# Projecting the block sums of a graph layer in the third stage instead of the last

## The diff under test

In the third stage the block sums are now made transposed, by three matmuls with the sums as the stationary side (`nodes_t`, `kinds_t`), copied by two ScalarE instructions, multiplied there with the output weights by three more matmuls (`project`, one turn later), copied once more and stored as rows of 128 columns instead of 272. The store is made in the turn s-5 instead of s-3. In the fourth stage the transposes and the projections are gone; the gathered rows are kept for all tiles, and VectorE adds a whole chunk at once. The zeroing of `sums` and `firsts` in the second stage shrinks to 128 columns too.

```diff
         q_rows = nc.dram_tensor("q_rows", [TROWS, HD], FP32).ap()
-        sums = nc.dram_tensor("sums", [TROWS, ROW], FP32).ap()
-        firsts = nc.dram_tensor("firsts", [FIRSTS, ROW], FP32).ap()
+        sums = nc.dram_tensor("sums", [TROWS, D], FP32).ap()
+        firsts = nc.dram_tensor("firsts", [FIRSTS, D], FP32).ap()
         window_tab = nc.dram_tensor("window_tab", [FIRSTS], I32).ap()
...
                 act.dma_start(sums[0:nfull * P, :].rearrange("(t p) d -> p t d", p=P),
-                              zero[:, :].unsqueeze(1).to_broadcast([P, nfull, ROW])).then_inc(inits_out, 16)
+                              zero[:, 0:D].unsqueeze(1).to_broadcast([P, nfull, D])).then_inc(inits_out, 16)
                 act.dma_start(q_rows[0:nfull * P, :].rearrange("(t p) d -> p t d", p=P),
-                              zero[:, 0:HD].unsqueeze(1).to_broadcast([P, nfull, HD])).then_inc(inits_out, 16)
+                              zero[:, :].unsqueeze(1).to_broadcast([P, nfull, HD])).then_inc(inits_out, 16)
                 act.dma_start(firsts.rearrange("(t p) d -> p t d", p=P),
-                              zero[:, :].unsqueeze(1).to_broadcast([P, FIRSTS // P, ROW])).then_inc(inits_out, 16)
+                              zero[:, 0:D].unsqueeze(1).to_broadcast([P, FIRSTS // P, D])).then_inc(inits_out, 16)
...
             member = sb("member", [P, 2, P], FP32, c3)
-            summed = sb("summed", [P, 2, ROW], FP32, c3)
+            nodes_t = sb("nodes_t", [P, 2, HD], FP32, c3)
+            kinds_t = sb("kinds_t", [KINDS, 2, P], FP32, c3)
+            rows = sb("rows", [P, 2, D], FP32, c3)
             zero_c = sb("zero_c", [P, 1], FP32, c3)
...
             pb = c3.enter_context(nc.psum_tensor("pb", [P, 512], FP32))
+            py = c3.enter_context(nc.psum_tensor("py", [P, 512], FP32))
             pq = c3.enter_context(nc.psum_tensor("pq", [P, 2, 512], FP32))
...
-                    sp.wait_ge(summed_copied, s + 1)
+                    sp.wait_ge(rows_ready, s + 1)
                     sp.sem_inc(pass_sp, 1)
...
                     at = sp.value_load(window_at[0:1, bass.ds(s, 1)], min_val=0, max_val=NT * P)
-                    sp.dma_start(sums[bass.ds(at + 1, P), :], summed[:, k % 2, :]).then_inc(sums_out, 16)
-                    sp.dma_start(firsts[bass.ds(s, 1), :].rearrange("s (a b) -> s a b", a=16),
-                                 summed[P - 1:P, k % 2, :].rearrange("p (a b) -> p a b", a=16)).then_inc(sums_out, 16)
+                    sp.dma_start(sums[bass.ds(at + 1, P), :], rows[:, k % 2, :]).then_inc(sums_out, 16)
+                    sp.dma_start(firsts[bass.ds(s, 1), :].rearrange("s (a b) -> s a b", a=8),
+                                 rows[P - 1:P, k % 2, :].rearrange("p (a b) -> p a b", a=8)).then_inc(sums_out, 16)
...
                         load_q(s + 3, (k + 3) % UNROLL)
-                    if has(s - 3):
-                        store(s - 3, (k - 3) % UNROLL)
+                    if has(s - 5):
+                        store(s - 5, (k - 5) % UNROLL)
                     if has(s - 1):
...
                     if late(s, 2):
+                        act.wait_ge(projected, s - 1)
+                    act.activation(nodes_t[:, k % 2, :], pb[:, 0:HD], ACT.Copy)
+                    act.activation(kinds_t[:, k % 2, :], pb[0:KINDS, HD:HD + P], ACT.Copy).then_inc(summed_copied, 1)
+
+                def copy_rows(s, k):
+                    act.wait_ge(projected, s + 1)
+                    if late(s, 2):
                         act.wait_ge(sums_out, 32 * s - 32)
-                    act.activation(summed[:, k % 2, 0:HD + KINDS], pb[:, 0:HD + KINDS], ACT.Copy).then_inc(summed_copied, 1)
+                    act.activation(rows[:, k % 2, :], py[:, 0:D], ACT.Copy).then_inc(rows_ready, 1)
...
                         copy_sums(s - 3, (k - 3) % UNROLL)
+                    if has(s - 4):
+                        copy_rows(s - 4, (k - 4) % UNROLL)
                     if has(s):
...
-                act.wait_ge(zero_c_set, 2)
+                act.wait_ge(zero_c_set, 1)
                 for par in range(2):
...
                         pe.sem_inc(pass_pe, 1)
-                    pe.matmul(pb[:, 0:HD + KINDS], member[:, k % 2, :], mt[:, k % 2, :], start=True, stop=True).then_inc(blocks_summed, 1)
+                    for c in range(2):
+                        pe.matmul(pb[:, c * P:(c + 1) * P], mt[:, k % 2, c * P:(c + 1) * P], member[:, k % 2, :], start=True, stop=True)
+                    pe.matmul(pb[0:KINDS, HD:HD + P], mt[:, k % 2, HD:], member[:, k % 2, :], start=True, stop=True).then_inc(blocks_summed, 1)
+
+                def project(s, k):
+                    pe.wait_ge(summed_copied, s + 1)
+                    pe.sem_inc(pass_pe, 1)
+                    if late(s, 1):
+                        pe.wait_ge(rows_ready, s)
+                        pe.sem_inc(pass_pe, 1)
+                    for c in range(2):
+                        pe.matmul(py[:, 0:D], nodes_t[:, k % 2, c * P:(c + 1) * P], wot[:, c, :], start=(c == 0), stop=False)
+                    pe.matmul(py[:, 0:D], kinds_t[:, k % 2, :], kindw[:, :], start=False, stop=True).then_inc(projected, 1)
...
                         take_q(a, c, s + 2)
+                    if has(s - 4):
+                        project(s - 4, (k - 4) % UNROLL)
                     if has(s - 2):
...
                     gp.wait_ge(firsts_added, 16 * (h + 1))
-                for t in range(NT):
-                    if t >= MS:
-                        gp.wait_ge(ms_turned, t - MS + 1)
-                    gp.indirect_dma_start(out=ms[:, t % MS, :], out_offset=None, in_=sums,
-                                          in_offset=bass.IndirectOffsetOnAxis(ap=node_row[:, t:t + 1].bitcast(U32), axis=0),
-                                          bounds_check=TROWS - 1, oob_is_err=False).then_inc(ms_in[t % MS], 16)
+                for c in range(CHUNKS):
+                    for t in range(edge[c], edge[c + 1]):
+                        gp.indirect_dma_start(out=ms[:, t, :], out_offset=None, in_=sums,
+                                              in_offset=bass.IndirectOffsetOnAxis(ap=node_row[:, t:t + 1].bitcast(U32), axis=0),
+                                              bounds_check=TROWS - 1, oob_is_err=False).then_inc(ms_in[c], 16)
...
             def _(pe):
-                def turn(t, r, uses_r, first):
-                    k = r % 2
-                    pe.wait_ge(ms_in[r], 16 * uses_r)
-                    if not first:
-                        pe.wait_ge(mst_copied, t - 1)
-                    for c in range(2):
-                        pe.transpose(pt4[:, k, c * P:(c + 1) * P], ms[:, r, c * P:(c + 1) * P], ident[:, :])
-                    pe.transpose(pt4[0:KINDS, k, HD:HD + P], ms[:, r, HD:HD + KINDS], ident[:, :]).then_inc(ms_turned, 1)
-
-                def project(t, k, first):
-                    pe.wait_ge(mst_copied, t + 1)
-                    if not first:
-                        pe.wait_ge(x_added, t - 1)
-                    for c in range(2):
-                        pe.matmul(py4[:, k, 0:D], mst[:, k, c * P:(c + 1) * P], wot[:, c, :], start=(c == 0), stop=False)
-                    pe.matmul(py4[:, k, 0:D], kst[:, k, :], kindw[:, :], start=False, stop=True).then_inc(out_done, 1)
-
                 pe.wait_ge(firsts_in, 16)
                 for h in range(2):
-                    last = pe.matmul(pf4[:, h, 0:ROW], first_same[:, h, :], ft[:, h, :], start=True, stop=True)
+                    last = pe.matmul(pf4[:, h, 0:D], first_same[:, h, :], ft[:, h, :], start=True, stop=True)
                 last.then_inc(firsts_summed, 1)
-                turn(0, 0, 1, True)
-                for t in range(MS):
-                    turn(t + 1, (t + 1) % MS, (t + 1) // MS + 1, t < 1)
-                    project(t, t % 2, t < 2)
-                with pe.Fori(1, NT // MS) as i:
-                    for r in range(MS):
-                        turn(MS * i + r + 1, (r + 1) % MS, i + 1 + (r + 1) // MS, False)
-                        project(MS * i + r, r % 2, False)
-                project(NT - 1, 0, False)
...
                 act.wait_ge(firsts_summed, 1)
-                act.activation(fs[:, :, :], pf4[:, :, 0:ROW], ACT.Copy).then_inc(firsts_copied, 1)
-                for t in range(NT):
-                    act.wait_ge(ms_turned, t + 1)
-                    if t >= 2:
-                        act.wait_ge(out_done, t - 1)
-                    act.activation(mst[:, t % 2, :], pt4[:, t % 2, 0:HD], ACT.Copy)
-                    act.activation(kst[:, t % 2, :], pt4[0:KINDS, t % 2, HD:HD + P], ACT.Copy).then_inc(mst_copied, 1)
-                    for c in range(CHUNKS):
-                        tiles = slice(edge[c], edge[c + 1])
-                        if c in after(t, 4):
-                            act.wait_ge(centred, c + 1)
-                            act.activation(sq[:, tiles, :], xs[:, tiles, :], ACT.Square).then_inc(squared, 1)
```

(67 more changed lines are left out.)

## The computation

```python
Q = (x @ Wq.T + bq).reshape(-1, 8, 32)      # K, V likewise; x is [6250, 128]
scores = jnp.einsum('ehd,egd->ehg', Q[src], K[tgt]) * scale
attn = jax.nn.softmax(scores, axis=-1)
msg = jnp.einsum('ehg,egd->ehd', attn, V[tgt]).reshape(-1, 256)
msg = msg + edge_emb[edge_types]
out_e = msg @ Wo.T + bo                      # Wo is [128, 256]
messages = jax.ops.segment_sum(out_e, src, num_segments=6250)
out = layernorm(x + messages)                # over the 128 features, eps 1e-5
```

## The kernel as it stood

| | |
|---|---|
| time, median of 3 (lowest to highest) | 3711.94 us (3703.98 to 3721.81) |
| profiled execution: time, span | 3720.57 us, 3718.8 us |
| busy: PE, PEld, DVE, ACT, POOL | 63%, 53%, 73%, 48%, 57% |
| mean granted TensorE clock | 0.801 |
| granted clock, 2000 to 2100 us (third stage) | 0.83 |
| granted clock, 3600 to 3719 us (fourth stage) | 0.50 |
| transfers | 679.84 MB, mean 183 GB/s |

### Its profile

One profiled execution on the slowest core, in us unless ns is written; L12 is line 12 of the kernel. 1 busy time (PEld: TensorE's weight loads), 2 busy tenths in 40 slices (PEclk: granted clock), 3 DMA queues, 4 the chain that ended last, 5 costly groups with the idle time before them and its releaser, 6 DMA issues. The chain is left out here.

```text
span 3718.8 us, 131752 instructions
## 1 busy us (share of the span) xinstructions
PE 2355.0 (63%) x49505; PEld 1975.4 (53%) x49505; DVE 2732.7 (73%) x4322; ACT 1790.7 (48%) x5250; POOL 2111.0 (57%) x2028
## 2 busy tenths in 40 slices
PE   8947301366666666666666666666666676667768
PEld 7923201355555555555555555555555565556646
DVE  8899998577777676777677776767677776678823
ACT  0012300455555565556555655556555555566612
POOL 0013200577666776676666766677667766677723
PEclk9999755687788887788788887778888878788865
DMA  1063100588888888888788888788888888864432
GB/s 36 0 213 114 67 0 0 170 247 239 224 227 231 237 234 224 229 230 238 224 230 231 242 228 229 219 241 235 226 230 231 237 230 224 224 137 84 83 90 80
DMA packets 397471, 679.84 MB, mean 183 GB/s; under 512 B 127779, under 2 KB 253522, under 8 KB 396780
## 3 DMA queue, kind: packets, MB, share of 16 engines
q0 software_dynamic: 158048, 423.44, 41.3%
q1 hardware_dynamic: 225500, 234.22, 22.8%
q10 hardware_dynamic: 13360, 14.07, 1.1%
HBM read 566.02 MB, written 71.54 MB: 171 GB/s over the span
## 5 line engine op out<-in xcount | busy, mean ns | idle before, releaser
L822 POOL DMA_INDIRECT kv<-kv_tab,slot_idx x1912 | 1983.9, 1038 | 1116.6 <-issue 565.5
L915 PE MATMUL po<-ad,kv 128*32 128x128 f32 x30592 | 1212.8, 333 | 702.1 <-DMA ad<-at 696.8
L915 PEld LDWEIGHTS po<-ad,kv 128*32 128x32 f32 x30592 | 1150.6, 137 | 801.3 <-issue 800.0
L858 ACT ACTIVATE ex<-sx 32x128 f32<-32x128 f32 x3824 | 1175.5, 307 | 451.0 <-DVE sx L1044 405.3
L843 ACT ACTIVATE qd<-qt 32x256 f32<-32x256 f32 x956 | 395.8, 414 | 565.4 <-DVE qt L978 390.9
L985 DVE STREAM_TRANSPOSE kt<-kv 128x1024 f32<-128x1024 f32 x478 | 564.9, 1220 | 0.0
L899 PE MATMUL ps<-kt,qd 128*32 128x64 f32 x15296 | 388.1, 230 | 228.9 <-issue 143.7
L899 PEld LDWEIGHTS ps<-kt,qd 128*32 128x32 f32 x15296 | 314.7, 115 | 295.3 <-issue 283.5
L1053 DVE TENSOR_TENSOR at<-ex,rm 128x512 f32<-128x512 f32 x478 | 309.0, 687 | 172.3 <-DMA ad<-at 171.4
L996 DVE STREAM_TRANSPOSE mt<-po 128x256 f32<-128x256 f32 x239 | 105.5, 442 | 427.1 <-PE po L915 401.7
L1029 DVE STREAM_TRANSPOSE sx<-ps 128x512 f32<-128x512 f32 x239 | 168.1, 703 | 163.8 <-PE ps L899 157.9
(11 more groups left out here) (182 smaller groups left out, 1741.7 us busy)
## 6 DMA issues: line engine op xcount, KB each, us to landing
ad<-at SPq DMA_DIRECT2D x1912, 64.0 KB
sums<-summed SPq DMA_DIRECT2D x239, 136.0 KB
kv<-kv_tab,slot_idx POOLq DMA_INDIRECT x1912
q_win<-q_rows SPq DMA_DIRECT2D x239, 128.0 KB
pos_row<-head_pos SPq DMA_DIRECT2D x239, 64.0 KB
kv_tab<-qkv SPq DMA_DIRECT2D x49, 256.0 KB, 2.0
sums<-zero ACTq DMA_DIRECT2D x1, 6936.0 KB, 21.8
q_rows<-zero ACTq DMA_DIRECT2D x1, 6528.0 KB, 38.5
```

Of the source, the lines that this page charges most:

```text
L822: gp.indirect_dma_start(out=kv[:, r, j, :], out_offset=None, in_=kv_tab, in_offset=bass.IndirectOffsetOnAxis(ap=slot_idx[:, k, j:j + 1].bi ...
L858: last = act.activation(ex[32 * q:32 * q + 32, k % 2, :, :, :].rearrange("p (f i) g h -> p i f g h", i=BT)[:, x], sx[32 * x:32 * x + 32, k ...
L915: last = pe.matmul(po[32 * x:32 * x + 32, k % 2, P * half:P * half + P], kv[:, k % RING, j, HD + g * DH:HD + (g + 1) * DH], ad[:, k % 2, : ...
```

## Forecast, written ahead of the run

TensorE was taken to bound the last stage, and transfers the third only in part. From 3712 us, less 53 for the last stage, plus 3 for the drain, less 15 for the store: 3647 us, range 3580 to 3705.

## Timing with the edit

New time over old: 0.9848, so faster.

| | before | after |
|---|---|---|
| median (lowest to highest) | 3716.88 us (3703.98 to 3726.87) | 3658.35 us (3658.04 to 3663.92) |
| ratio, 95% interval | | 0.9848 (0.9814 to 0.9882) |
| profiled span | 3718.8 us | 3656.6 us |
| mean granted clock | 0.801 | 0.838 |

A forecast was written before the change was run, and what follows sets the result against it.

The forecast's parts named there:

- The fourth stage: Last stage, first gather to end: gathers 1.38 us apart replace TensorE's 2.4 us tile steps, 81 us instead of 134, 53 less.
- The drain: End of the third stage: it becomes longer and gives back about 3 us.
- TensorE's added work lies inside its wait: Third stage: twelve matmul instructions for two add 1.2 us a supertile, inside a 3 us wait for the spread attention weights.
- ScalarE's copies lie in its slack: Third stage: two more copies of 0.25 to 0.3 us, sums 1 us later; 1.7 us idle before exponentials just holds.
- The danger that it named: Third stage: exponentials and VectorE pushed 0.3 us or more a supertile, 72 us, ending at 3734 us; slower given 0.10.
- The narrower store: Third stage: 72 KB less stored a supertile, 0.3 us each if transfers alone bound it; counted as 15 us over 239.

## Looking back

### Why the prediction was right, and where it was off

The prediction was a sum: 53 us less in the fourth stage, 3 more in the drain of the third, 15 less there for the smaller store, TensorE's and ScalarE's added work at nothing. The main cause of the measured outcome is the fourth stage. There TensorE transposed and projected tile after tile in steps of 2.4 us; with that gone the stage runs at the pace of GpSimd's gathers, 1.30 us apart, and lasts 83.8 instead of 134.3 us from its first gather. With the fourth stage alone replaced, and the third stage's sums left unprojected, the kernel took 3663.2 us against 3719.1: 56 of the 58.5 us that the whole change gave (3658.4 against 3716.9). The trace of that run places 51 us in the fourth stage; the rest is within the scatter of the third, in which two executions of one program differed by 7 us.

- **The fourth stage, forecast 53 us less: right.** Measured are 50.5 us from the first gather on, and 3.2 us before it, in the exchange of the rows that windows share. The forecast of 81 us from the first gather on was made of 66 us of gathers, 3 to land and 12 for the rest; it came to 70.7 us between the first and the last issue, and 13.1 us after that. The closeness is partly luck: the step of 1.38 us was read from the first two gathers, while the later ones come 1.30 us apart, which makes 62.4 us of 48 steps; the other 8.3 us, which the forecast did not have, are nearly all eleven gathers that took 1.1 to 2.5 us instead of 1.0.
- **The drain, forecast 3 us more: right in kind.** It grew by 4.5 us. With the old order of the turns it took 32.1 to 35.1 us in six kernels; in the two with the new order, where the projection comes one turn later and the store two turns later than before, 39.6 and 39.9 us.
- **TensorE's added work lies inside its wait: right, though mis-sized and not the whole account.** The prediction read 100 us as eight supertiles of 12.5 us and a wait of 3 us each; the count there of the matmuls of the spread weights with the values (1095, 128 to a supertile) gives 8.6 supertiles of 11.7 us with a wait of 2.9 us, which changes nothing in the argument. The added work is 1.57 us a supertile, not 1.2 (block sums and projection 2.31 us instead of 0.74): the twelve instructions took 0.19 us each, not the 0.16 that came of scaling the fourth stage's nine by the clock. The wait for the spread of the weights fell from 2.93 to 2.04 us, by less than the added work, and the matmuls with the values, which follow that wait, became 0.36 us shorter.
- **ScalarE's copies lie in its slack: right, with more room than forecast.** Two idle copies added to the kernel before left its time as it was (ratio 1.000, 0.998 to 1.002) and took 0.54 us out of a wait for VectorE of 1.66 us. The prediction held that slack to be nearly used after the change; in the kernel after, 183.3/199.4 = 0.92 us of it were left in every supertile. The danger that it named, copies and later sums that push the exponentials by 0.3 us or more in each supertile, did not come about.
- **The narrower store, forecast 15 us less: right in kind, too large.** Alone, in the kernel before, it gave 7.4 us (3 to 12), where a stage bound by transfers alone would have given about 70.
- **The clock: missing from the prediction.** The prediction took TensorE's clock in the third stage to stay at 0.83. With ten idle matmul instructions a supertile in the kernel before, the clock in that stage went from 0.81 to 0.89 and the kernel took 17.5 us less (ratio 0.9953, 0.9937 to 0.9970). In the kernel after, whose added work is of similar size (1.57 us a supertile against 1.32), it was 0.86.
- **What stays open.** By the ratios, the fourth stage alone gave 54 us, the idle matmuls 17 and the narrow store 7; less 4.5 for the drain that would make about 74 us, if such gains add up, which no run tested. 56.5 were measured by the ratio, and what the new third stage adds to the new fourth is 5 us only (3663.2 against 3658.4), 3 of which lie in the exchange of shared rows. Some 18 us are thus given back or never came. It is not the copies by themselves. The clock rose less than under the idle matmuls (0.86 against 0.89), and the block sums and projection, unlike the idle work, wait for VectorE and ScalarE and are waited for; which of these it is, or how much of it is scatter (the ratios have intervals of 4 to 13 us to each side), no run tells.

The sum was 3647 us and the time 3658.4; 5 of these 11 us lie in the time of before, 3712 us when the prediction was made and 3716.9 in the comparison. The forecast was 65 us of gain and 58.5 came. The term that was too large is the third stage's: 15 us for the store less 3 for the drain, 12 in all, where the runs show about 5. That it came no further off owes something to luck: the gain that goes with the clock was left out, and a loss of about its size, whose cause is open, was left out too.

### What to carry to other kernels

Look for a stage at the end of a kernel in which one engine steps alone, and ask whether its work fits into the waits of a long pipelined stage before it: 1.6 us a supertile, 239 times, did not make that stage longer, while 49 tiles of the same kind of work cost 50 us where they stood alone. Where TensorE waits for transfers at a granted clock below 1, added work can even pay, as it did in one kernel here, so such a forecast needs the clock as a term of its own. Price a transfer saved in a stage that transfers bind only in part from a run in which it alone is changed; the share of bytes (about 70 us) overstated it here nearly ten times.

### What the runs showed of the hardware

Matmuls that nobody reads made a kernel faster: the mean granted clock between 900 and 3300 us rose from 0.81 to 0.89, a mean between the levels of 1.2 and 2.4 GHz, and the same matmuls of the weights with the values took 309 instead of 335 ns each in the mean. Not every group follows that mean: the score matmuls kept theirs (230 and 231 ns).

In the kernel after, GpSimd's gathers in the fourth stage took 1.0 us each (the first two 1.07 and 1.04), except eleven that took 1.1 to 2.5 us. Each of the eleven began while VectorE ran an operation with two SBUF sources (`tensor_tensor` over a chunk), and ended 0.86 to 0.88 us after that operation did, however long it had still to run. Gathers that began just before such an operation took 1.0 us, as the first one below. The timeline of the kernel after:

```profile
3591.11 1.00 POOL L1150 DMA_INDIRECT ms<-sums,node_row  x1 [0.30 <-issue]
3591.47 1.89 DVE L1193 TENSOR_TENSOR xs<-ms,xs 128x1664 f32<-128x1664 f32 x1 [34.63 <-DMA ms<-sums,node_row]
3592.41 1.82 POOL L1150 DMA_INDIRECT ms<-sums,node_row  x1 [0.30 <-issue]
3593.40 1.89 DVE L1194 TENSOR_REDUCE stat<-xs 128x13 f32<-128x1664 f32 x1
3594.54 1.00 POOL L1150 DMA_INDIRECT ms<-sums,node_row  x1 [0.30 <-issue]
...
3595.55 1.89 DVE L1196 TENSOR_TENSOR xs<-xs,stat 128x1664 f32<-128x1664 f32 x1
3595.84 2.46 POOL L1150 DMA_INDIRECT ms<-sums,node_row  x1 [0.30 <-issue]
```

The gather that began beside the reduction, which has one source, took 1.0 us, and so did the seven others that began beside one. The Trainium skill, "GPSIMD Engine Reference", section Specifications, says that GpSimd shares its SBUF interfaces with VectorE, with contention under instructions with two SBUF inputs; the trace agrees, with 8.2 us lost over 49 gathers. No experiment here moved one against the other.
